# Fractal stage: the halves of the rows become the outer loop, x1 is stored and x loaded by halves, and the statistics of x are spread over eleven units

## The edit

- The unit index now has the half as the outer index: units 0 to 7 are the first half, 8 to 15 the second.
- The first half of x1 is stored, and the first half of the next x loaded, after unit 7 has been put back; the second after unit 15.
- `over_rows` runs once for every unit, without adding the halves in PSUM; its result is evicted every unit instead of once for two. `over_columns` runs eight times a sample instead of four and adds the halves up in PSUM.
- `H0` has two buffers. `logs` waits for the squares (`squared`) instead of for the write-back.
- The statistics of x are split into extremes (`SLABS`) and spreads (`GROUPS`) and are placed at the end of units 0 to 10.
- The chain to the coefficients transposes the raw extremes of each channel beside the variance, and applies the scales on all rows at the end.

```diff
+    SLABS = (1, 2, 1, 1, 2, 1, 1, 2, 1, 2, 1)
+    GROUPS = (4, 2, 3, 4, 2, 3, 4, 2, 3, 2, 3)
-        H0 = z.sb("H0", [P, WP, CG])
+        H0 = z.sb("H0", [P, 2, WP, CG])
...
             def finish(s, following):
-                after(sp, sem["x_back"], U(s, UN))
                 for t in range(T):
+                    done = NCG * (t + 1)
                     r0 = t * (H // 2)
+                    after(sp, sem["x_back"], U(s, done))
                     sp.dma_start(d["x1"][s.e, r0:r0 + H // 2], X[ONCE[t], s.par, t])\
                       .then_inc(x1_stored[t], 16)
-                if following is not None:
-                    for t in range(T):
+                    if following is not None:
                         after(sp, x1_stored[t], s.e * 16 + 16)
                         load(following, t)
...
             def scale(s, u):
-                cg, t = divmod(u, T)
+                t, cg = divmod(u, NCG)
...
-                after(act, sem["h_ready"], U(s, u))
+                after(act, sem["h_ready"], U(s, u) - 1)
...
-                    after(act, sem["x_back"], U(s, u) - 2)
+                    after(act, sem["squared"], U(s, u) - 2)
...
-                    if cur and u >= 5 and u % 2 == 1:
-                        keep_rows_done(cur, (u - 5) // 2)
...
+                    if cur and u >= 3:
+                        keep_rows_done(cur, u - 3)
...
+            def over_rows(s, u):
+                t, cg = divmod(u, NCG)
+                after(pe, sem["x1_ready"], U(s, u) + 1)
+                after(pe, sem["zev_done"], U(s, u) - 1)
+                for yq in range(NYQ):
+                    last = pe.matmul(PS[0:YQ * CG, 4 + u % 2, yq * 64:yq * 64 + 64],
+                                     X1[:, u % 4, yq * YQ:yq * YQ + YQ, :].rearrange("p y c -> p (y c)"),
+                                     Fr[:, t, :], start=True, stop=True)
+                last.then_inc(sem["zps_ready"], 1)
+
+            def over_columns(s, w):
+                t, j = divmod(w, NCG // 2)
+                after(pe, sem["zev_done"], U(s, 2 * w + 2))
...
+                    last = pe.matmul(PS[:, 6, j * P:j * P + P],
+                                     Zs[:, w % 2, yq].rearrange("p c q -> p (c q)"),
+                                     Dc[:, yq, :], start=(w == 0 and yq == 0), stop=(t == T - 1 and yq == NYQ - 1),
+                                     skip_group_check=True)
...
                     if cur:
                         boxes(cur, u)
+                    if cur and u >= 2:
+                        over_rows(cur, u - 2)
...
+                    if cur and u >= 5 and u % 2 == 1:
+                        over_columns(cur, (u - 5) // 2)
...
-            def stats_of_x(s, k):
...
+            def extremes_of_x(s, k):
+                if k in (1, NYQ):
+                    arrived(s, k // NYQ)
...
+            def spread_of_x(s, i):
+                t, g = divmod(i, G)
+                if g == 0:
+                    arrived(s, t)
+                last = dve.bn_stats(sx.bn[:, t, g, :], X[:, s.par, t, :, 2 * g:2 * g + 2])
...
-                    if nxt and 3 <= u <= 9:
-                        for k in range(2 * (u - 3) + (u == 9), 2 * (u - 3) + 2 + (u >= 8) + (u == 9)):
-                            stats_of_x(nxt, k)
...
+                    if nxt and u == 13:
                         after(dve, sem["sx_out"], nxt.e * 4 + 4)
...
+                        coefficients(nxt)
+                    if nxt and u < len(SLABS):
+                        for n in range(max(SLABS[u], GROUPS[u])):
+                            if n < SLABS[u]:
+                                extremes_of_x(nxt, k)
+                                k += 1
+                            if n < GROUPS[u]:
+                                spread_of_x(nxt, i)
+                                i += 1
```

More of the change, by code:

```diff
@@ L203, in pass_fractal @@
     UN = NCG * T
+    PAIRS = UN // 2
+    SLABS = (1, 2, 1, 1, 2, 1, 1, 2, 1, 2, 1)
+    GROUPS = (4, 2, 3, 4, 2, 3, 4, 2, 3, 2, 3)
     with Scope(nc, "a_") as z:
         X = z.sb("X", [P, 2, T, W, C])
-        H0 = z.sb("H0", [P, WP, CG])
+        H0 = z.sb("H0", [P, 2, WP, CG])
         Hb = z.sb("H", [P, 2, 3, WP, CG])
@@ L216, in pass_fractal @@
         ident = z.sb("ident", [P, P])
-        ones2 = z.sb("ones2", [2, P])
+        ones = z.sb("ones", [2 * C, P])
         half = z.sb("half", [P, C])
         eps = z.sb("eps", [P, 1])
-        par4 = z.sb("par4", [P, 4, C])
+        setup = z.sb("setup", [P, 8, C])
+        par4, mv = setup[:, 0:4], setup[:, 4:8]
         alp = z.sb("alp", [P, 2, C])
-        mv = z.sb("mv", [P, 4, C])
         run = z.sb("run", [P, 2, YQ * C])
         MM = z.sb("MM", [P, 2, C])
-        mx = z.sb("mx", [P, 2, C])
-        nm = z.sb("nm", [P, 2])
-        ext = z.sb("ext", [2, 3])
+        mx = setup[:, 6:8]
+        ext = z.sb("ext", [2 * C, 1])
+        spans = setup[0:2 * C, 4:6].rearrange("p k c -> p (k c)")
         rng = z.sb("rng", [P, 4])
@@ L230, in pass_fractal @@
         cf = z.sb("cf", [P, 2, 2, C])
-        rows4 = z.sb("rows4", [1, 2, P])
+        rows4 = setup[0:1].rearrange("p (k q) c -> p k (q c)", k=2)
         sx = GroupStats(z.sb, "sx", T, W)
@@ L240, in pass_fractal @@
         names = ("const_in", "xs_ready", "h_ready", "m_ready", "ln_done", "t_ready",
-                 "z_ready", "x1_ready", "x_back", "spread_done", "zps_ready", "zev_done", "modes_ready", "modes_out", "modes_stored",
+                 "z_ready", "x1_ready", "squared", "x_back", "zps_ready", "zev_done", "modes_ready", "modes_out", "modes_stored",
                  "coef_ready", "sx_in", "sx_out", "s1_in", "s1_out", "root_in", "root_out",
@@ L311, in _ @@
         def _(pool):
-            pool.memset(ones2[:], 1.0)
+            pool.memset(ones[:], 1.0)
             pool.memset(eps[:], 1e-7)
@@ L349, in scale @@
                         after(act, x_in[s.par][j], s.use * 16 + 16)
-                after(act, sem["h_ready"], U(s, u))
+                after(act, sem["h_ready"], U(s, u) - 1)
                 for k in range(0, CG, 2):
                     c = cg * CG + k
-                    last = act.activation(H0[:, PAD:PAD + W, k:k + 2], X[:, s.par, t, :, c:c + 2], ACT.Relu,
+                    last = act.activation(H0[:, u % 2, PAD:PAD + W, k:k + 2], X[:, s.par, t, :, c:c + 2], ACT.Relu,
                                           scale=cf[:, s.par, 0, c:c + 1], bias=cf[:, s.par, 1, c:c + 1])
@@ L367, in affine @@
             def affine(s, u, k):
-                cg = u // T
+                cg = u % NCG
                 if k == 0:
                     after(act, sem["t_ready"], U(s, u) + 1)
-                    after(act, sem["zps_ready"], s.e * NCG + (u // 2 - 1))
+                    after(act, sem["zps_ready"], U(s, u) - 3)
                     after(act, sem["x_back"], U(s, u) - 3)
@@ L379, in put_back @@
             def put_back(s, u):
-                cg, t = divmod(u, T)
+                t, cg = divmod(u, NCG)
                 after(act, sem["x1_ready"], U(s, u) + 1)
-                act.activation(X[:, s.par, t, :, cg * CG:cg * CG + CG], X1[:, u % 4], ACT.Copy)                   .then_inc(sem["x_back"], 1)
+                act.activation(X[:, s.par, t, :, cg * CG:cg * CG + CG], X1[:, u % 4], ACT.Copy)\
+                   .then_inc(sem["x_back"], 1)
             def squares_of_x1(s, u):
-                cg, t = divmod(u, T)
+                t, cg = divmod(u, NCG)
                 after(act, sem["x1_ready"], U(s, u) + 1)
@@ L390, in squares_of_x1, with keep_rows_done @@
                     g = 2 * cg + j
-                    last = act.activation(square[:, COUNT * j:COUNT * j + COUNT], X1[:, u % 4, :, 2 * j:2 * j + 2], ACT.Square,
-                                          scale=-float(COUNT), bias=total[:, s.par, t, g:g + 1],
+                    last = act.activation(square[:, COUNT * j:COUNT * j + COUNT], X1[:, u % 4, :, 2 * j:2 * j + 2],
+                                          ACT.Square, scale=-float(COUNT), bias=total[:, s.par, t, g:g + 1],
                                           accum_out=spread[:, s.par, t, g:g + 1])
[L394 to L400, removed]
+                last.then_inc(sem["squared"], 1)
+            def keep_rows_done(s, u):
+                w, half = divmod(u, 2)
+                after(act, sem["modes_ready"], s.e * PAIRS + (w - 1))
+                after(act, sem["zps_ready"], U(s, u) + 1)
+                act.activation(Zs[:, w % 2, :, half, :], PS[0:YQ * CG, 4 + half, :].rearrange("p (y q) -> p y q", q=64),
                                ACT.Copy).then_inc(sem["zev_done"], 1)
@@ L432, in body @@
                         put_back(prev, UN - 2 + u)
+                    if cur and u >= 3:
+                        keep_rows_done(cur, u - 3)
+                    elif prev and u < 3:
+                        keep_rows_done(prev, UN - 3 + u)
+                    if prev and u == 4:
+                        after(act, sem["modes_ready"], prev.e * PAIRS + PAIRS)
```

(134 more changed lines are left out.)

## What the kernel has to compute

```python
def _L0(x, gamma, beta, moving_mean, moving_var):      # x is _gn(x) of the line below
    mn, mx = min(x, (1, 2, 3)), max(x, (1, 2, 3))      # of a whole sample
    x = (x - mn) / (mx - mn + 1e-7)
    measures = stack([box_sum(x, r) for r in (2, 4, 8, 16)])    # depthwise, SAME
    log_measures = log(measures + 1e-7)
    alphas = slope of log_measures over log(scales)
    return (alphas - moving_mean) / sqrt(moving_var + 1e-3) * gamma + beta

x = x + _L0(_gn(x), ...)          # _gn: 16 groups of two channels, mean and variance of a sample
x = x + _L1(_gn(x), ...)          # begins with a DCT over columns and an rfft over rows, 32 modes each
```

## Baseline

| what | value |
|---|---|
| median of 3 runs | 7965.88 us (7959.32 to 7972.02) |
| span of the profiled execution | 7970.4 us |
| busy over the span: TensorE, VectorE, ScalarE | 84%, 68%, 50% |
| 1800 to 2200 us: TensorE, VectorE, ScalarE busy | 323.40, 336.21, 307.18 us of 400 |
| 1609 to 1724 us (units 3 to 9 of a sample) | 85.81, 104.76, 76.09 us of 115, granted clock 0.84 |
| 1724 to 1820 us (the other nine units) | 86.99, 72.59, 90.18 us of 96, granted clock 1.00 |
| load of x (3,584 KB each), issue to landing | 18.7 us |
| store of x1 (3,136 KB each), issue to landing | 18.9 us |

### Its profile

The page is one execution under the profiler, slowest core; times in us unless marked ns, Lnnn a source line. Parts: engine busy times, 40 slices in busy tenths (PEclk is TensorE's granted clock), DMA queues, the critical chain, the costliest instruction groups (busy, mean ns, idle before and its releaser), DMA issues. The chain is left out here.

```text
span 7970.4 us, 108046 instructions
## 1 busy us (share of the span) xinstructions
PE 6708.9 (84%) x35680; PEld 4239.3 (53%) x35680; DVE 5427.4 (68%) x10777; ACT 3991.1 (50%) x5926; POOL 334.4 (4%) x274
## 2 busy tenths in 40 slices
PE   5888888887888888849999979999999999636998
PEld 2444445444444445537777755565666666523443
DVE  7888888888888888755666665555555555366665
ACT  4777787777777777832222213434343434201211
POOL 0000000000000000001000000000000000000101
PEclk9899999888888898979999989999999999668999
DMA  1111111111111111156566667767676766399999
GB/s 79 71 71 70 71 66 42 48 59 71 71 71 71 71 71 71 34 160 207 194 198 206 209 219 177 179 165 178 163 182 164 180 166 170 108 331 282 319 330 306
DMA packets 793681, 1176.73 MB, mean 148 GB/s; under 512 B 201842, under 2 KB 683618, under 8 KB 780226
## 3 DMA queue, kind: packets, MB, share of 16 engines
q1 hardware_dynamic: 640450, 916.81, 38.0%
q10 hardware_dynamic: 133120, 140.54, 6.7%
q0 software_dynamic: 19712, 114.31, 3.6%
HBM read 706.59 MB, written 464.91 MB: 147 GB/s over the span
## 5 line engine op out<-in xcount | busy, mean ns | idle before, releaser
L451 PE MATMUL a_PS<-a_H,a_band 128*128 128x448 f32 x5120 | 2196.3, 586 | 354.4 <-DVE a_H L556 227.7
L451 PEld LDWEIGHTS a_PS<-a_H,a_band 128*128 128x128 f32 x5120 | 1026.4, 206 | 1374.1 <-issue 1095.8
L1263 PE MATMUL d_PS<-d_N,d_Bd 128*128 128x504 f32 x3072 | 1376.2, 600 | 80.2 <-ACT d_R L1370 56.8
L365 ACT ACTIVATE a_L<-a_PS,a_eps 128x896 f32<-128x896 f32 x1024 | 1024.8, 1001 | 444.6 <-PE a_PS L451 443.7
L1263 PEld LDWEIGHTS d_PS<-d_N,d_Bd 128*128 128x128 f32 x3072 | 577.5, 194 | 735.4 <-issue 731.8
L1446 DVE TENSOR_TENSOR d_X<-d_R,d_X 128x504 f32<-128x504 f32 x512 | 347.9, 679 | 878.0 <-ACT d_R L1370 878.0
L374 ACT ACTIVATE a_X<-a_L,a_alp 128x224 f32<-128x224 f32 x1024 | 816.4, 798 | 5.9 <-DVE a_L L565 5.9
L563 DVE TENSOR_TENSOR a_L<-a_L 128x1792 f32<-128x1792 f32 x256 | 517.6, 2022 | 361.4 <-ACT a_L L365 361.2
L1370 ACT ACTIVATE d_R<-d_PS,d_b 128x504 f32<-128x504 f32 x512 | 347.3, 681 | 781.9 <-PE d_PS L1263 673.2
L1121 DVE SCALAR_TENSOR_TENSOR c_XO<-c_PS,c_XC 128x128 f32<-128x128 f32 x1792 | 471.2, 409 | 317.8 <-PE c_PS L993 317.8
L1574 DVE TENSOR_TENSOR e_OUT<-e_PS,e_X 112x224 f32<-112x224 f32 x1024 | 430.4, 538 | 262.4 <-PE e_PS L1528 172.8
(11 more groups left out here) (188 smaller groups left out, 7604.4 us busy)
## 6 DMA issues: line engine op xcount, KB each, us to landing
d_X<-tmp_x SPq DMA_DIRECT2D x512, 252.0 KB, 5.0
a_X<-in_x SPq DMA_DIRECT2D x32, 3584.0 KB, 18.7
c_XC<-tmp_x SPq DMA_DIRECT2D x224, 512.0 KB, 4.5
tmp_x<-d_X SPq DMA_DIRECT2D x512, 204.8 KB
tmp_x<-a_X SPq DMA_DIRECT2D x32, 3136.0 KB, 18.9
tmp_x<-c_XO SPq DMA_DIRECT2D x128, 784.0 KB, 6.8
d_XR<-tmp_x ACTq DMA_DIRECT2D x256, 392.0 KB, 5.6
e_X<-tmp_x SPq DMA_DIRECT2D x128, 784.0 KB, 15.5
```

The lines of the kernel that those rows point to most:

```text
L365: act.activation(out, PS[:, b0:b0 + 2, 0:2 * W], ACT.Ln, bias=eps[:, 0:1]).then_inc(sem["ln_done"], 1)
L451: last = pe.matmul(PS[:, 2 * (j % 2) + k, 0:2 * W], band[:, pos, :], Hb[:, u % 2, level, y1:y1 + HALF, :].rearrange("p y c -> p (y c)"), s ...
L1263: last = pe.matmul(PS[:, c % 2, 0:NW], Bd[:, c * 3 + s, :], N2[:, c % 4, :, s:s + NY], start=(s == 0), stop=(s == 2))
```

## Timing with the edit

Run time went down by 4.4%.

The kernel after takes 7620.18 us (median of 4 runs, 7613.84 to 7629.42) against 7968.35 us before (4 runs beside them): a ratio of 0.9563, 95% interval 0.955 to 0.9577. That is 348 us less. The profiled spans are 7623.4 and 7970.4 us.

The account below looks back on a forecast made before the run. VectorE was taken to bound eleven units (139 us), ScalarE five (54 us), plus perhaps 2 us added work: 195 to 198 us a sample, 14 to 16 less. Fourteen samples save about 205 us: 7,762 us, range 7,700 to 7,850.

Parts of the forecast that it names:

- the two reasons that the prediction named: Fractal stage: 49 us of statistics a sample spread over eleven units, and VectorE's wait for the load of x gone.
- The load wait should go: Fractal stage, units with statistics: VectorE's wait for the load of x, 8.6 us a sample, should disappear.
- A sample lasts 211.4 us before: Fractal stage before the change: seven units with statistics take 114.8 us, the other nine 96.6 us.
- A sample comes to 195 to 198 us after: Fractal stage after the change: one sample of sixteen units, 14 to 16 us less than before.
- 139 us for eleven heavy units: Units with statistics after the change, at VectorE's pace: 11 x 8.2 us plus 49 us of statistics.
- 54 for five light ones: Units without statistics after the change, at ScalarE's pace: 5 x 10.7 us.
- VectorE's own work: Units without statistics: 10.7 us less 2.50 us idle waiting for ScalarE's logarithms, about 8.2 us a unit.
- The first and the last sample hardly change: Fractal stage: only fourteen of sixteen samples gain, about 205 us in all.
- The added work costs perhaps 2 us a sample: Evictions (4.7 us of ScalarE) and over_columns (7.9 us of TensorE) vanish in eleven units, cost 2 us in five.
- the way to a slower kernel: TensorE or ScalarE ends the units, 12.6 us added work stays every sample: 8,008 us; chance of slower 0.06.
- The shorter chain is worth little: Chain to the coefficients: little gain, since the units holding it already ran near 10.7 us.

## Looking back

### Why the prediction was right in its direction and too small in its size

The kernel became faster for the two reasons that the prediction named, and by 348 us instead of some 205, to a time outside its range of 7,700 to 7,850 us. The step that failed most is the length of one sample after the change, put at 195 to 198 us: it measured 189.9 us. The next is its length before, put at 211.4 us: it measured 213.7.

The main cause of the gain is that VectorE, which has 177 us of work in each sample in both kernels, idles 13.3 us a sample instead of 36.4. Two parts of the change do that. With the statistics of x put back into seven units the kernel took 7798.79 us, so spreading them over eleven is worth 179 us (185 us by the profiles, ahead of the last `combine`). With the stores and loads put back behind the sixteenth unit as well it took 7964.21 us, so transfers by halves are worth another 165 us (149.5 by the profiles). That last kernel equals the kernel before (ratio 1.0002, 0.9991 to 1.0014), so the rest of the change comes to nothing in sum.

- **The load wait should go: right; its size, 8.6 us a sample, was too small.** It was read as VectorE's idle time at the line that waits, 103.1 us, divided by twelve samples. The stretch of 2,500 us holds eleven of these waits, so it is 9.4 us each. Taking away the late transfers saved 149.5 us ahead of the last `combine` (3439.11 to 3289.65 us), 10.7 us in each of fourteen samples. Where the late load was put back, VectorE waited 10.4 us for it and its unit grew by 10.4 us. In the kernel before, the unit ahead of the wait was longer in most samples (12.3 to 13.8 us instead of 10.8), which shortens the idle time at the waiting line without shortening the two units together. The 8.6 us is not a term of the forecast's sum, which holds the wait within the 211.4 us.
- **A sample lasts 211.4 us before: too small.** It was measured once, from the end of `combine` of unit 3 in one sample to the same place in the next. The long one of the units ahead of the wait (12.5 us) fell outside that interval at its start, and a short one (10.8 us) fell inside at its end. Fourteen samples average 213.7 us. The step makes 14 x 2.2 = 31 us.
- **A sample comes to 195 to 198 us after: the step that failed most.** It measured 189.9 us. The sum was 139 us for eleven heavy units (those with statistics), 54 for five light ones, 2 for added work and a margin, which the middle of the range, 196.5, puts at 1.5. The eleven take 136 us, 3 less: VectorE's own work was put at 8.2 us a unit, by subtracting a single idle time of 2.50 us from an average unit of 10.7. The very unit in which the 2.50 us stands lasts 10.8 us, and VectorE is busy 7.86 us of it. The five take 52.2 us with the added work in them, 4 less: the first after the statistics lasts 8.6 us, and averaging that short unit over nine in the kernel before hid that it now counts for one in five. The margin of 1.5 us was not needed. Against these stand 1.8 us a sample for occasional slower units, mostly the one at a sample's start (in seven of fourteen samples 12.8 to 14.7 us instead of 10.9). The step makes 14 x 6.6 = 92 us.
- **The first and the last sample hardly change: half right.** The last does not (162.7 and 162.5 us). The first has no late load, yet went from 193.1 to 184.4 us; 1.3 us more were saved ahead of it.
- **The remaining 6 us lie behind the stage or between profile and median.** The spans differ by 5 us more than the last `combine` does, within the scatter of some 20 us that this part shows.
- Together 31 + 92 + 10 + 6 us make up the 139 us between the 208 that the terms gave (14 x 14.9) and the 348 measured.
- **The added work costs perhaps 2 us a sample: right, as far as tested.** The change added 8.2 us of TensorE and 4.7 us of ScalarE a sample. Taking back 6.0 and 2.9 us of these saved 37 us in the whole kernel and 1.4 us a sample, so the way to a slower kernel, with all 12.6 us standing in every sample, did not come about.
- **The shorter chain is worth little: not tested by itself.** The kernel with spreading and early transfers undone equals the kernel before, so the chain and all other parts come to nothing in sum. No run took the chain apart from the rest.

Not tried: the spreading with late transfers. In the eleven-unit placement the first statistics would wait for x from the first unit on, so the spreading needs the early load, and its 179 us are its price only with that load in place.

### What to carry to other kernels

Where an engine's work per period is fixed, count its idle time per period and ask how much of it the change can fill: VectorE had 177 us of work in every 213.7, so up to 36 us were there to be won, and 23 were. Work with freedom of place belongs in the periods in which its engine waits for others, and its data must be early enough for that: moved from seven units to eleven, the same instructions cost 12.9 us a sample less. Average a period over many turns before a difference of two periods is multiplied by their number. A turn that lacks one of two costs shows the price of the other only if it is like the rest otherwise: the first sample has no late load, but spreading brought it 7.8 us and each later sample 12.9. And count the waits in a stretch before their sum is divided.

### What the runs showed of the hardware

TensorE's granted clock was lower where it waited for VectorE, and in the units compared here that cost nothing. In the seven heavy units of the kernel before, with TensorE busy 85.81 of 115 us, it averaged 0.84 of full speed (full speed is the 2.4 GHz level), and 1.00 in the nine light ones. After the change it averaged 0.94 in the eleven heavy units (windows view):

```profile
1611.30:1749.20 137.90, 124.70 (x516) 76.21 (x515) 134.73 (x188) 120.76 (x182) 3.67 (x1) 0.94 0.28 103
```

Five heavy units show that the duration did not follow the clock. They are the same in the kernel before and in the one with early transfers and the statistics back in seven units, 73.4 us in both (14.0, 15.3, 13.8, 13.7 and 16.7 us). The windows view gives them at 0.87 and 0.92:

```profile
1630.90:1704.40 73.50, 56.43 (x202) 33.80 (x201) 72.74 (x103) 53.04 (x79) 3.67 (x1) 0.87 0.02 4
```

```profile
1752.10:1825.60 73.50, 57.74 (x231) 34.90 (x231) 72.71 (x104) 55.06 (x83) 3.67 (x1) 0.92 0.08 26
```

In one place the duration did follow the clock. Unit 2 of the kernel before, a light one ahead of the wait for x, lasts 10.8 us in four of fourteen samples, with a granted clock of 1.00, and 12.3 to 13.8 us in the other ten, at 0.86 or 0.75. VectorE has the same work in each (windows view):

```profile
1809.67:1820.50 10.83, 7.78 (x45) 5.38 (x43) 7.86 (x11) 10.50 (x18) 0.00 (x0) 1.00 1.00 339
1596.62:1609.08 12.46, 9.41 (x44) 6.11 (x43) 7.85 (x11) 10.48 (x18) 0.00 (x0) 0.86 0.97 337
2024.06:2037.77 13.71, 10.67 (x44) 6.54 (x42) 7.86 (x12) 10.62 (x18) 0.00 (x0) 0.75 0.97 344
```

The wait for x took these 1.5 to 3 us up: the samples with a short unit 2 average 214.1 us, those with a long one 213.5. What made the clock fall in ten samples and not in four, the runs do not show.
